# Last block of a mixture of experts: split activation halves, reordered products, a bank of its own for the low sum

## What was changed

The last block alone is handled differently. TensorE's four transposes go in two pairs, one into the left half of bank 6 and one into the right half of bank 5, each announced by itself. ScalarE cuts the high half, and VectorE the low half, in two pieces of 128x256, one for each pair. TensorE begins its products once the first piece of the high half is there: first the eight products of the high half, with an announcement of their own (`y_high_done`), then the four of the low half, which go into bank 0 in place of the second half of the result bank. `y_high` waits for the high products, `y_sum` for all, and reads the low part from bank 0.

```diff
@@ def y_sum(i) of VectorE
-                dve.scalar_tensor_tensor(ysb[i % 3], bank[Y_BANK[i % 3]][:, D:2 * D], y_f[:, i, 1:2], yhi[i % 3],
+                y = bank[Y_BANK[i % 3]][:, D:2 * D]
+                if i == NB - 1:
+                    dve.wait_ge(y_done, NB)
+                    y = bank[0][:, 0:D]
+                dve.scalar_tensor_tensor(ysb[i % 3], y, y_f[:, i, 1:2], yhi[i % 3],
                                          ALU.mult, ALU.add).then_inc(y_ready, 1)
@@ end of VectorE
-            a_low(NB - 1)
+            for m in range(2):
+                dve.wait_ge(ah_ready, NB + m)
+                part = slice(m * D, (m + 1) * D)
+                dve.scalar_tensor_tensor(aTl[:, part], aTh[:, part], -LOW, bank[(6, 5)[m]][:, part], ALU.mult, ALU.add).then_inc(al_ready, 1)
             y_sum(NB - 1)
@@ def y_high(i) of ScalarE
-                se.wait_ge(y_done, i + 1)
+                if i == NB - 1:
+                    se.wait_ge(y_high_done, 1)
+                else:
+                    se.wait_ge(y_done, i + 1)
@@ end of ScalarE
-            a_high(NB - 1)
+            for m in range(2):
+                se.wait_ge(aT_done, NB + m)
+                part = slice(m * D, (m + 1) * D)
+                se.activation(aTh[:, part], bank[(6, 5)[m]][:, part], ACT.Copy, scale=1.0 / LOW).then_inc(ah_ready, 1)
             y_high(NB - 1)
@@ end of TensorE
-            trans_a(NB - 1)
-            down(NB - 1, e_down)
+            pe.wait_ge(act_ready, NB)
+            for m in range(2):
+                for c in range(2 * m, 2 * m + 2):
+                    last = pe.transpose(bank[(6, 5)[m]][:, c * P:(c + 1) * P], act[:, c * P:(c + 1) * P], ident[:, :])
+                last.then_inc(aT_done, 1)
+            pe.wait_ge(y_ready, NB - 3)
+            y = bank[Y_BANK[(NB - 1) % 3]]
+            wh_ = w2h[:, bass.ds(e_down, 1), :, :].rearrange("p a c d -> p (a c) d")
+            wl_ = w2l[:, bass.ds(e_down, 1), :, :].rearrange("p a c d -> p (a c) d")
+            for m in range(2):
+                pe.wait_ge(ah_ready, NB + m)
+                for c in range(2 * m, 2 * m + 2):
+                    for w_ in (wh_, wl_):
+                        last = pe.matmul(y[:, 0:D], aTh[:, c * P:(c + 1) * P], w_[:, c, :],
+                                         start=(c == 0 and w_ is wh_), stop=(c == FC - 1 and w_ is wl_))
+            last.then_inc(y_high_done, 1)
+            for m in range(2):
+                pe.wait_ge(al_ready, NB + m)
+                for c in range(2 * m, 2 * m + 2):
+                    last = pe.matmul(bank[0][:, 0:D], aTl[:, c * P:(c + 1) * P], wh_[:, c, :], start=(c == 0), stop=(c == FC - 1))
+            last.then_inc(y_done, 1)
```

More of the change, by code:

```diff
@@ L234, in gated_attention_moe @@
         high1_ready, low1_ready, high2_ready, low2_ready = (sem(n) for n in ("high1_ready", "low1_ready", "high2_ready", "low2_ready"))
-        yf_ready = sem("yf_ready")
+        yf_ready, y_high_done = sem("yf_ready"), sem("y_high_done")
         parts_ready = sem("parts_ready")
```

## What the kernel has to compute

```
def moe_forward(hidden_states, router_w, w1, w2, w_gate, w_up, w_down):
    ...
    for e in range(E):
        mask = (expert_ids == e)[:, None]
        f1 = permuted * mask @ w1[e]
        g, u = jnp.split(f1, 2, axis=-1)
        act = jax.nn.silu(g) * u
        out = out + jnp.where(mask, act @ w2[e], 0.0)
    unperm = jnp.zeros_like(out).at[sorted_pos].set(out)
    combined = (unperm.reshape(T, TOPK, h) * scores[..., None]).sum(axis=1)
    shared = jax.nn.silu(x @ w_gate) * (x @ w_up) @ w_down
    return (combined + shared).reshape(b, s, h)
x = x + jnp.tanh(g_xattn[0]) * _L0_xattn_ref(_layernorm(x, axis=-1), ctx_512, ...)
x = x + jnp.tanh(g_ffn[0]) * _L0_ffn_ref(_layernorm(x, axis=-1), ...)
```

## Baseline

| what | value |
|---|---|
| time, median of 3 runs | 224.39 us (223.32 to 224.44) |
| time of the profiled execution | 225.15 us |
| its span in the trace | 223.4 us |
| PE (TensorE matmul) busy | 204.6 us, 92% |
| DVE (VectorE) busy | 158.4 us, 71% |
| ACT (ScalarE) busy | 129.6 us, 58% |
| POOL (GpSimd) busy | 66.7 us, 30% |
| granted TensorE clock, mean | 0.982 of full |

### Its profile

The page is one execution under the profiler, slowest core; times in us unless marked ns, Lnnn a source line. Parts: engine busy times, 40 slices in busy tenths (PEclk is TensorE's granted clock), DMA queues, the critical chain, the costliest instruction groups (busy, mean ns, idle before and its releaser), DMA issues.

```text
span 223.4 us, 4143 instructions
## 1 busy us (share of the span) xinstructions
PE 204.6 (92%) x1156; PEld 127.6 (57%) x1156; DVE 158.4 (71%) x470; ACT 129.6 (58%) x215; POOL 66.7 (30%) x69
## 2 busy tenths in 40 slices
PE   7998549999999989999999999999999999999930
PEld 2464234464798644567676665666657666665720
DVE  0859999997589899699347878688787754444520
ACT  2237929637896084639188887988784443344320
POOL 6000000000000000057004566444585865534332
PEclk9999979999999999999999999999999999999995
DMA  6999700000221520249935988979855755642332
GB/s 130 414 425 417 312 0 0 0 1 3 94 95 45 239 94 0 75 165 199 285 108 139 300 126 255 172 177 249 114 105 90 124 89 96 92 76 25 36 39 23
DMA packets 21896, 30.32 MB, mean 136 GB/s; under 512 B 13778, under 2 KB 17234, under 8 KB 20466
## 3 DMA queue, kind: packets, MB, share of 16 engines
q1 hardware_dynamic: 17312, 23.75, 33.3%
q0 software_dynamic: 4416, 6.03, 18.2%
q10 hardware_dynamic: 146, 0.27, 0.5%
HBM read 21.39 MB, written 5.64 MB: 121 GB/s over the span
## 4 chain that ended last, share of the span: by engine, by line
PE 73%; DVE 17%; ACT 3%; DMA 2%; issue 2%; POOLq 1%
PE bank L1167 27%; PE bank L1185 9%; PE bank L1238 6%; PE bank L1222 5%; PE bank L1224 5%; PE bank L1223 5%; PE bank L1188 5%; PE bank L1175 4%; DMA early<-in_ctx_w 2%; PE bank L1125 2%; DVE early L651 1%; PE bank L1136 1%; PE bank L1056 1%; DVE w1l L492 1%; DVE w2l L497 1%
## 5 line engine op out<-in xcount | busy, mean ns | idle before, releaser
L401 POOL DMA_INDIRECT mid<-h_rows,rows x23 | 26.7, 1159 | 111.3 <-DVE rows L766 91.8
L1167 PE MATMUL bank<-w1h,mid 128*128 x184 | 59.0, 379 | 0.0
L426 POOL DMA_INDIRECT out_rows<-early,rows x23 | 36.3, 1578 | 40.3 <-DMA out_rows<-early,rows 35.9
L1167 PE MATMUL bank<-w1l,mid 128*128 x92 | 34.9, 379 | 0.0
L815 DVE SCALAR_TENSOR_TENSOR xT_sb<-bank,act_e,sg 128x512 f32<-128x512 f32 x23 | 17.3, 751 | 19.0 <-PE bank L1167 19.0
L1238 PE MATMUL bank<-wd_sb,early 128*128 128x256 f32 x128 | 29.0, 382 | 0.4 <-DVE early L651 0.4
L1167 PEld LDWEIGHTS bank<-w1h,mid 128*128 128x128 f16 x184 | 18.4, 100 | 18.6 <-issue 0.2
L1238 PEld LDWEIGHTS bank<-wd_sb,early 128*128 128x128 f32 x128 | 24.0, 190 | 4.6 <-DVE early L651 1.3
L990 ACT ACTIVATE sg<-bank,silu_e 128x512 f32<-128x512 f32 x23 | 15.8, 687 | 16.4 <-PE bank L1167 16.3
L1222 PE MATMUL bank<-hTh,wsh 128*128 128x512 f16 x64 | 24.2, 379 | 1.2 <-DVE x_sb L833 0.8
L1224 PE MATMUL bank<-hTh,wsl 128*128 128x512 f16 x64 | 24.2, 379 | 0.0
(11 more groups left out here) (202 smaller groups left out, 319.7 us busy)
## 6 DMA issues: line engine op xcount, KB each, us to landing
stage<-in_w SPq DMA_DIRECT2D x8, 1024.0 KB, 5.3
stage<-in_w SPq DMA_DIRECT2D x8, 512.0 KB, 6.1
xT_sb<-in_xT SPq DMA_DIRECT2D x2, 512.0 KB, 6.8
x_sb<-in_x SPq DMA_DIRECT2D x2, 512.0 KB, 7.4
w1l<-in_wg SPq DMA_DIRECT2D x1, 1024.0 KB, 9.8
w1l<-in_wu SPq DMA_DIRECT2D x1, 1024.0 KB, 11.7
wd_sb<-in_wd SPq DMA_DIRECT2D x1, 1024.0 KB, 19.1
h_rows<-w2l SPq DMA_DIRECT2D x2, 512.0 KB, 2.6
```

What stands on the lines that cost most here:

```text
L401: pool.indirect_dma_start(out=xg[b % NX], out_offset=None, in_=h_dram, in_offset=bass.IndirectOffsetOnAxis(ap=rows[:, b:b + 1], axis=0)).t ...
L426: pool.indirect_dma_start(out=out, out_offset=bass.IndirectOffsetOnAxis(ap=rows[:, b:b + 1], axis=0), in_=ysb[b % 3], in_offset=None, comp ...
L1167: last = pe.matmul(bank[(0, 2)[side]][:, :], x_[s][:, k * P:(k + 1) * P], w_[:, bass.ds(e, 1), k, side * F:(side + 1) * F].rearrange("p a ...
```

## Timing with the edit

Change in run time: -0.38%.

The changed kernel takes 222.71 us (median of 22 runs, 222.27 to 225.07), the kernel before, timed beside it, 223.81 us (22 runs, 223.07 to 224.86). The medians lie 1.10 us apart; the ratio is 0.9962 with a 95% interval of 0.9947 to 0.9977, which is 0.85 us less (0.52 to 1.19). Timed a second time, on the chip of the experiments, the change had 223.02 us against 224.10 us, ratio 0.9936 (0.9894 to 0.9979). So it is faster, by something near half a per cent. A ratio, with its interval, is taken over the runs that were not in a slower state of the chip, and is not the quotient of the two medians (0.9951 here).

A forecast was written before the change was run, and what follows sets the result against it. The last block's end was taken as one chain through ScalarE, VectorE, TensorE, ScalarE, VectorE and GpSimd's final scatter-add. The sum's whole 1.37 us gain was to arrive: 224.39 - 1.37 = 223.0 us, range 222.2 to 224.0.

The forecast's parts named there:

- The sum on the chain: Last block: without the low half and low products on the path, the last sum ends at 215.42, 1.37 us earlier.
- each piece on ScalarE 0.48 us: ScalarE, last block's high half: two 128x256 pieces at 0.48 us each, ending by 213.18 and 213.66.
- 0.13 us from the end of a piece to the first product: Hand-over to TensorE in the last block: the same 0.13 us as before, now behind ScalarE's piece.
- the second piece set the end of the high products: TensorE, last block: four products, half of 1.19 us, follow the second piece's hand-over and lead to 214.39.
- the low products end just about when the sum wants them: TensorE, last block: four low products behind the high ones end near 215.0, beside the high path.
- GpSimd followed: Final scatter-add on GpSimd: can start near 216.18, 0.76 us behind the sum, so the whole 1.37 us arrives.
- The fear that the scatter-adds, now closer together, would disturb each other: Last scatter-add meets the one before in the DMA queue, lands in 6.8 instead of 3.9 us: end at 225.9 us.

## Looking back

### Why the prediction was right, with a gain a little too large

**The main cause.** The kernel got faster because the last block's chain no longer holds VectorE's low half, and because the eviction of the high result runs beside the low products. Measured from the end of the sum of the block before the last to the start of the last scatter-add, the tail fell from 4.33 us to 3.05 us, by 1.28 us, in two traces of the change alike. The new order with whole halves, the low sum in its own bank and the early eviction kept, gave 3.32 us, so it earns 1.01 of the 1.28 us; the split into pieces on top of it earns the other 0.27 us, and alone only 0.18 us (4.15 us). With the pieces and the new order but an eviction that waits for all twelve products, in one bank, it was 3.44 us: the own bank, with the early eviction that it allows, is worth 0.39 us of the whole.

**The sum on the chain: right, short by 0.08 us.** The forecast had the last sum 1.37 us earlier; it came 1.29 us earlier, counted like the tail from the end of the sum of the block before the last. Three parts of the forecast's way to the end of the high products were wrong, and two of them offset each other. It gave each piece on ScalarE 0.48 us, from a 128x256 eviction that writes 32-bit results; by the rows of the trace after, a piece took 0.38 us, and the two together 0.65 us, hardly more than the 0.60 us of the whole half:

```profile
L1061 ACT ACTIVATE early<-bank x2: 376/381/386, 211.7 to 212.0; 128x256 f16<-128x256 f32 x2
```

(durations in ns, least, median, most). It took 0.13 us from the end of a piece to the first product, which is what VectorE's low half needed before; behind ScalarE's piece it was 0.24 us (212.12 to 212.36). And it let the second piece set the end of the high products, with half of the eight (0.60 us) behind it. In truth the second piece was there in time, and all eight products ran from the first piece on, 1.19 us as before. The forecast's own figures say the same: with the first piece there by 213.18, eight products from 213.31 end at 214.50 and not at the 214.39 that it used, so that its gain should have read 1.26 us. That the whole came out so near is in part luck: a piece that was 0.10 us too long stood against a hand-over that was 0.11 us too short. Counted from the same mark, the eviction was forecast 1.2 us behind and started 1.24 us behind.

**What was missing** is at the end of the chain. The forecast had the low products end just about when the sum wants them, and put nothing in its sum for that meeting. The last sum waits for them by a wait of its own (0.05 us, and 0.06 us behind it), and started 0.08 us behind the eviction's end where it was 0.04 us before; the rest of the 0.08 us is the 0.04 to 0.05 us by which the eviction itself was later than forecast.

**GpSimd followed, as forecast.** The last scatter-add starts 0.78 us behind the sum's end, as before (0.77 us). It had little to spare: GpSimd was done with the scatter-add before at 214.66 (213.12 and 1.54 us), 0.04 us behind the sum's end at 214.62. Unhindered it needs 0.30 us between two (2.7 us over 9), against the 0.74 us that it sat idle here, so by estimate a sum earlier by more than some 0.4 us would have had to wait for GpSimd. The rows of the scatter-adds after the change, first the one before the last, then all of them:

```profile
213.12 1.54 POOL L426 DMA_INDIRECT out_rows<-early,rows  x1 [2.80 <-DMA out_rows<-early,rows]
```

```profile
  issue: 2.7, 9
...
DMA to landing us min/median/max: 3.5/3.9/9.0
```

The fear that the scatter-adds, now closer together, would disturb each other did not come true. The last one started 2.28 us behind the one before (215.40 less 213.12), which took 3.7 us to land, so it did not wait for it. It landed in 3.5 us, and in 3.8 us in the second trace of the change, against 3.7 us before; the slow landings, up to 9.0 us, are earlier in the loop. The trace ended 5.60 us behind its start, the second one 5.94 us, against 5.85 us before.

**From the tail to the time: partly open.** The tail gave 1.28 us; the medians fell by 1.10 us and, in a second timing, by 1.08 us, while the ratio of the first says 0.85 us (0.52 to 1.19) and that of the second, 0.9936, about 1.4 us (0.5 to 2.4). The forecast of 223.0 us, range 222.2 to 224.0, holds the measured 222.71 us, helped by a kernel before that timed 223.81 us beside the change and not the 224.39 us that the forecast started from: the start was 0.58 us too high and the gain 0.27 us too large against the medians, and these two offset each other. The ratio of 0.9962 lies inside 0.5%, where the forecast had put 0.36, and not beyond it, where it had put 0.60. Why the time gained some tenths less than the tail is not settled. The stages ahead, where the work is the same, are one candidate: in six traces of five kernels (the one before, the change twice and three variants of it), the sum of the block before the last started anywhere from 210.98 to 212.74 us. For the traces before and after, most of that difference is older than the loop over blocks. The first product of the blocks, in the timelines of before, of after and of the change a second time:

```profile
109.33 0.38 PE L1167 MATMUL bank<-w1h,mid 128*128 x1
```

```profile
108.74 0.38 PE L1180 MATMUL bank<-w1h,mid 128*128 x1
```

```profile
108.23 0.38 PE L1180 MATMUL bank<-w1h,mid 128*128 x1
```

Of the 0.87 us by which the sum of the block before the last was earlier in the trace after, 0.59 us are there already. No part of it belongs to the change, which acts 100 us later; a reader who subtracts the two spans credits it with 2.4 us. The loop varies too: from that first product to the start of the sum of the block before the last, the two traces of the change took 103.13 us and 104.10 us, where they run the same program.

### What to carry to other kernels

At the end of a kernel, where nothing is left to overlap, list for each engine what it really needs: products of the half that is ready first can run while the other half is still being made, and an eviction can run beside products that go to another bank. Splitting operations into pieces is worth little where the next engine still waits for all of them (0.18 us here). For a gain of half a per cent, compare a stretch between two marks on both sides of the change: in two traces of the change it repeated to 0.01 us, while their spans differed by 0.8 us.

### What the runs showed of the hardware

- The first product started 0.24 us behind ScalarE's piece (212.12 to 212.36) and 0.25 us behind the whole half in the run with whole halves, but 0.13 us behind VectorE in the trace before. The releasing engine is not the difference: TensorE's sequencer went on 0.04 us behind the release in both (piece ended at 212.114, wait from 212.151; low half ended at 213.984, next instruction at 214.023). But after the change the wait for the piece is an instruction of its own, ahead of the one that carries the long fulfilled wait for an older sum and follows 0.11 us later (at 212.262); before, that last instruction carries the awaited wait itself. With pieces alone, where it does so too although more waits stand ahead, the first product came as soon behind VectorE as before. No run put the two waits the other way round. The wait's row:

```profile
L1295 PEldq EVENT_SEMAPHORE  x1: 51/51/51, 212.2 to 212.2; - x1
```

- The releaser that a row names can be wrong. In the trace after, the first product's wait is put down to the sum of the block before the last ("<-DVE early L855"), since it ended 0.01 us earlier; the program makes it wait only for a sum two blocks older. In the run with whole halves, where that sum ended 0.30 us ahead, the row names ScalarE's high half. Likewise the last scatter-add of before was put down to a DMA, though it started 0.77 us behind the sum, as after, where the row names VectorE.
